# The block stage's residual: reloaded in four transfers, and waited for at the addition

### Which function is being tuned?

```
h = concat(patch_embedding(x), txt)          # 16 batches x 272 tokens x 128 channels
res = layernorm(h)                           # input of the block
z   = second half of (res @ in_w.T + in_b)
y   = selective scan of the first half       # the stage before
o   = y * (z * sigmoid(z)) @ out_w.T + out_b + res
h   = h + layernorm(o) * ln_g + ln_b         # the addition
h   = h + experts(layernorm(h))              # the stages behind
```

### Which lines change?

The reload of hT becomes four transfers of four batches each, with a semaphore for each. GpSimd waits for all four ahead of the addition of batch 0, and no longer at the head of its program for the stage. GpSimd's two steps also change places in the list.

```diff
-        (..., lg_mm, lg_ev, h_back) = (
+        (..., lg_mm, lg_ev) = (
...
+        h_back = [sem(f"h_back{g}") for g in range(B // QUAD)]
...
         def block_pool(pool):
             def add(b, s):
 
+                if isinstance(b, int) and b == 0:
+                    for g in range(B // QUAD):
+                        pool.wait_ge(h_back[g], 16)
                 pool.wait_ge(aff_ok, b + 1)
                 apart(pool)
                 nc.gpsimd.tensor_tensor(row(hT, b), row(hT, b), row(oT, b), ALU.add).then_inc(h2_ok, 1)
...
-            pool.wait_ge(h_back, 16)
-            pipelined(pool, (add, 6), (gate_y, 2))
+            pipelined(pool, (gate_y, 2), (add, 6))
...
             sp.wait_ge(stage_done[1], 4)
-            sp.dma_start(hT, h_save).then_inc(h_back, 16)
+            for g in range(B // QUAD):
+                part = slice(g * QUAD, (g + 1) * QUAD)
+                sp.dma_start(hT[:, part, :], h_save[:, part, :]).then_inc(h_back[g], 16)
```

More of the change, by code:

```diff
@@ L1243, in scan_pool @@
             more_slots(pool, slot)
-        (z_mm, z_exp, z_log, z_sig, z_gate, yz_ok, o_mm, o_ok, aff_ok, h2_ok, lg_mm, lg_ev, h_back) = (
+        (z_mm, z_exp, z_log, z_sig, z_gate, yz_ok, o_mm, o_ok, aff_ok, h2_ok, lg_mm, lg_ev) = (
             sem(n) for n in ("z_mm", "z_exp", "z_log", "z_sig", "z_gate", "yz_ok", "o_mm", "o_ok", "aff_ok", "h2_ok",
-                             "lg_mm", "lg_ev", "h_back"))
+                             "lg_mm", "lg_ev"))
+        h_back = [sem(f"h_back{g}") for g in range(B // QUAD)]
         m = Scratch()
```

### What does the profiler show before the change?

How to read it: one execution, slowest core, us unless ns; L and a number is a source line. 1 busy time by engine, 2 the same in 40 slices (tenths; PEclk the granted TensorE clock), 3 DMA queues, 4 the chain that set the end, 5 groups by cost and what they waited for, 6 DMA issues and landing times.

```text
span 839.6 us, 8550 instructions
## 1 busy us (share of the span) xinstructions
PE 531.5 (63%) x2264; PEld 343.7 (41%) x2265; DVE 520.3 (62%) x907; ACT 337.5 (40%) x682; POOL 417.4 (50%) x324
## 2 busy tenths in 40 slices
PE   4987876663355234778488873551285769766782
PEld 3855554431222111223355541441253646654561
DVE  0689999996999966991155652667637066335110
ACT  1666676654344313543478862120031123113220
POOL 3133333443666516752134321215447888888775
PEclk9998998666555558899599995555589889888987
DMA  5313331414411305500200003531002323233332
GB/s 171 106 53 102 102 102 54 160 53 120 196 47 52 126 1 200 199 1 1 107 1 0 0 1 139 200 102 31 10 26 29 38 39 38 42 42 38 44 38 25
DMA packets 41698, 59.51 MB, mean 71 GB/s; under 512 B 5910, under 2 KB 34380, under 8 KB 40892
## 3 DMA queue, kind: packets, MB, share of 16 engines
q1 hardware_dynamic: 27952, 40.59, 14.8%
q0 software_dynamic: 12976, 17.73, 10.7%
q10 hardware_dynamic: 732, 0.75, 0.3%
HBM read 38.58 MB, written 20.33 MB: 70 GB/s over the span
## 4 chain that ended last, share of the span: by engine, by line
DVE 28%; POOL 23%; issue 18%; PE 17%; DMA 6%; ACT 4%; ACTq 1%; SPq 1%; DVEq 1%; POOLq 0%
POOL out L1692 12%; POOL work L1682 7%; DVE work L1009 4%; DVE xs L550 3%; DVE xs L545 3%; PE psum L224 2%; DVE psum L985 2%; PE psum L1262 2%; ACT psum L861 2%; PE psum L477 2%; DMA x_rows<-work 2%; PE psum L825 1%; DVE xs L1537 1%; DVE work L413 1%; PE psum L821 1%
## 5 line engine op out<-in xcount | busy, mean ns | idle before, releaser
L1692 POOL DMA_INDIRECT out<-xs,work x64 | 106.6, 1666 | 24.9 <-issue 18.6
L1682 POOL DMA_INDIRECT work<-x_rows,work x64 | 75.5, 1179 | 38.1 <-DVE xs L1667 19.2
L1783 DVE TENSOR_TENSOR xs<-psum,xn 128x512 f32<-128x512 f32 x16 | 11.0, 689 | 117.2 <-PE psum L1730 111.4
L563 POOL TENSOR_TENSOR xs<-xs,dtx 128x544 f32<-128x544 f32 (+1 forms) x16 | 24.0, 1497 | 111.7 <-ACT dtx L524 111.7
L1764 ACT ACTIVATE xs<-psum,vec 128x512 f32<-128x512 f32 x64 | 44.0, 687 | 79.6 <-PE psum L1720 78.0
L1730 PE MATMUL psum<-dt,xs 128*128 128x128 f32 x512 | 64.6, 287 | 0.1
L1730 PEld LDWEIGHTS psum<-dt,xs 128*128 128x128 f32 x512 | 62.6, 203 | 1.4 <-issue 0.5
L802 PE MATMUL psum<-work,ident 128*128 128x272 f32 x64 | 34.9, 701 | 43.8 <-POOL work L1157 43.8
L1720 PE MATMUL psum<-work,dt 128*128 128x512 f32 x128 | 60.8, 619 | 0.7 <-ACT work L1757 0.7
L550 DVE SCALAR_TENSOR_TENSOR xs<-work,convw_s,xs 128x272 f32<-128x272 f32 (+1 forms) x96 | 56.0, 648 | 0.0
L1628 DVE TENSOR_TENSOR dtx<-work,lowx 128x2048 bf16<-128x2048 f32 x24 | 54.4, 2321 | 0.0
(11 more groups left out here) (231 smaller groups left out, 1339.2 us busy)
## 6 DMA issues: line engine op xcount, KB each, us to landing
first<-patches_in SPq DMA_DIRECT2D x16, 432.0 KB, 3.3
dt<-w_in SPq DMA_DIRECT2D x2, 2048.0 KB, 9.2
dt_tab<-dt SPq DMA_DIRECT2D x16, 255.0 KB, 3.4
dt_tab<-dtx SPq DMA_DIRECT2D x16, 255.0 KB, 4.0
work<-bc_tab SPq DMA_DIRECT2D x8, 510.0 KB, 6.6
h_save<-work SPq DMA_DIRECT2D x1, 2176.0 KB, 8.0
work<-bc_head SPq DMA_DIRECT2D x2, 1088.0 KB, 10.5
work<-h_save SPq DMA_DIRECT2D x1, 2176.0 KB, 9.0
```

The lines of the kernel that those rows point to most:

```text
L1682: pool.indirect_dma_start(gath[u % 3][:, j, :], None, x_rows, bass.IndirectOffsetOnAxis(ap=idx[:, e, g:g + 1], axis=0)).then_inc(gathered[ ...
L1692: pool.indirect_dma_start(out, bass.IndirectOffsetOnAxis(ap=idx[:, e, g:g + 1], axis=0), oute[u % 2][:, j, :], None, compute_op=ALU.add).t ...
```

### How long did it take before?

| what | us |
|---|---|
| time, median of 3 runs | 843.92 |
| lowest and highest run | 841.46, 849.09 |
| the profiled execution's own time | 841.37 |
| span of the profiled execution | 839.6 |
| PE busy in the span | 531.5 |
| DVE busy | 520.3 |
| POOL busy | 417.4 |
| ACT busy | 337.5 |

### Faster or slower?

| what | before | after |
|---|---|---|
| time, median of 6 runs each, us | 841.50 | 859.70 |
| lowest and highest run, us | 840.80, 849.09 | 857.41, 861.20 |
| span of the profiled execution, us | 839.6 | 855.6 |

The account below looks back on a forecast made before the run. The prediction took the block stage's ring of engines, closed once per turn, as the bound. 12 turns at about 1.1 us are 13.2 us; less 0.7 us, 12.5 us stay, giving 856.5 us, range 851.5 to 861.

Parts of the forecast that it names:

- The ring, and the late addition: Block stage: the product issued ahead of the addition starts TensorE's mean 1.25 us later; a turn takes about 6.45 us.
- Later turns lose less: Block stage: before, later turns take nearer 5.6 us, with TensorE's own queue as a co-limit, so they lose less.
- The head: Start of the block stage: products no longer wait for the residual's load; no more than about 0.7 us comes back.
- The split load: Residual's load at the block stage's start: splitting it hides nothing more, as the addition is due only at 427.
- The sum: Block stage: 13.2 us lost less 0.7 us regained leaves 12.5 us, which the fence behind the stage passes on.

### Why the forecast of slower held, and which of its sizes were off

The main cause is the change of places of GpSimd's two steps. The new order alone, on the kernel before, took 860.02 us against 843.30 (1.0193, interval 1.0154 to 1.0231); the rest of the change with the old order took 841.54 us (0.9989, interval 0.9969 to 1.001). The block stage is a ring, closed once per turn: mean of the second norm, centering, square, rstd of the first norm, affine, addition, and again the mean. GpSimd takes its work in order. With the product first, the addition waits for VectorE's gate and then for the product's 1.34 us, though it needs neither: it starts 2.39 us behind the affine step, and 0.28 us behind it in the kernel before. With the product halved to 0.76 us, 0.58 less, the mean turn fell by 0.57 us, from 6.80 to 6.23.

Point by point:

- **The ring, and the late addition: right.** The forecast had one turn grow from 5.23 to about 6.45 us, since the mean starts 1.25 us later (the two add up to 6.48). The trace after has 6.64 us in such a turn, with the addition straight behind the product. What the forecast left out is the mean itself: with TensorE idle for 1.14 us ahead of it, it holds 0.74 us of the turn in place of 0.47.
- **"Later turns lose less": wrong, and the step that was mis-sized.** The forecast took 1.1 us for each of twelve turns, on the ground that TensorE's own queue limits the later turns too. In the early turns the traces show 5.25 us before and 6.61 after (a loss of 1.36), in the middle 5.60 and 6.99 (1.39), and in the last interval with a product in both, after the z matmuls have ended, 4.71 and 6.53 (1.82). So the middle turns were longer before, and yet none of the later turns lost less. Over the eleven intervals the mean is 5.38 and 6.80 us, 15.64 us in all; with what the first addition lost (19.56 us into the stage against 17.92 with the old order and the rest of the change, 1.64, a rough figure, as TensorE's clock differs at the head of these two traces) the ring cost about 17.3 us and not 13.2. The middle turns are those that `pipelined` runs in its loop on VectorE, turns 10 to 15 with the additions 4 to 9; in the trace of the kernel before, VectorE's gate has twelve register instructions there, from 447.6 to 475.6 us, and none in the turns written out. That these make the middle turns longer was not tested.
- **The head: right in kind; its size depends on the pair of kernels.** The forecast gave back at most 0.7 us, since TensorE does two z matmuls ahead of the first output projection. In the old order, with the moved wait alone, the projection came 0.94 us sooner and the first addition 2.3 us sooner; 1.2 us of the rest is TensorE's clock, which in that run reached 2.4 GHz 3.5 us earlier within the stage. The stage was 1.6 us shorter in the trace, and the time 841.11 us, 0.997 with an interval of 0.9949 to 0.9992. In the new order, the first addition came 0.73 us sooner with the moved wait and the split load than without them, and the stage was 0.8 us shorter; that trace, too, has TensorE at 2.4 GHz for a while early on, from 411.0 to 414.4 us. How much of the earlier clock the wait brings stays open, but with the swap alone, the wait still at the head, the clock rose as early.
- **The split load: right.** The forecast gave it nothing, as the addition is due long after the load has landed. With the old order, the stage took 103.17 us with four transfers and 103.10 with one.
- **The sum.** 12.5 us were forecast on top of 843.92. In the traces the stage grew by 15.57 us: about 17.3 for the ring, 2.1 back at the head, and 0.4 between the twelfth addition and the fence's end. The stages around it add 0.4, and the span grew by 16.0. The measured 859.70 us lies in the range given, 851.5 to 861, above its middle, because the ring was priced too low by more than the head was (4.1 us against 1.4). The base helped: the 843.92 us were the median of three runs, six gave 841.50 and the 19 later ones 843.30, so that the growth is 18.2 or 16.4 us by medians, against the 12.5 forecast.

### What carries over to other kernels?

On an engine that works in order, the order of two independent steps is a dependency: what is issued second waits for all that the first waits for. Before two steps change places, look which of them is in the chain that closes the turn, and put that one first; here the swap cost about 17 us, while the rest of the change brought about 2 us in the old order (841.54 against 843.30, an interval that includes no change) and 0.3 us in the new one (859.70 against 860.02, less than the spread). Such edits are best timed apart: what little the moved wait brings can't be seen beside what the order of two steps costs.

### What did the runs show of the hardware that was not expected?

TensorE's granted clock at the head of the stage rose from 0.50 to 1.00 (1.2 to 2.4 GHz) at different distances from the same start of work: 15.1 us after the first z matmul in the kernel before, and 11.5 to 11.8 us after it in the five others, one of which has GpSimd's wait at the head as before. Between the kernel before and that with only the wait moved, this made more of the head's difference (1.2 us of 2.3) than the earlier projection did (0.94). Each kernel has one trace, so a difference of 1 to 2 us at the head of a stage can't be put down to an edit from a pair of traces.

At the stage's end it goes the other way. From the last addition to the first copy behind the fence the kernel before took 7.49 us; there the clock fell 3.2 us after the start of that addition. In the changed kernel, and in those with the moved wait alone, the old order and the new order alone, it fell 1.3 to 2.1 us after it, and the stretch took 8.14 to 8.22 us; with half of the product, 0.6 us after it, and 8.69 us. So the longer end goes with the clock, and not with the moved wait.
